# Eight-core graph kernel: GpSimd and ScalarE order around the step loop, transposed key rows, and TensorE order of the last step

**Profile.** How to read it: one execution, slowest core, us unless ns; L and a number is a source line. 1 busy time by engine, 2 the same in 40 slices (tenths; PEclk the granted TensorE clock), 3 DMA queues, 4 the chain that set the end, 5 groups by cost and what they waited for, 6 DMA issues and landing times.

```text
span 366.9 us, 5488 instructions; the slowest of 8 cores (360.4 to 366.9 us)
## 1 busy us (share of the span) xinstructions
PE 319.7 (87%) x1812; PEld 256.7 (70%) x1812; DVE 229.7 (63%) x690; ACT 232.6 (63%) x454; POOL 194.8 (53%) x184
## 2 busy tenths in 40 slices
PE   7869799888898799868999999999999999973970
PEld 6334344554656689757999898989888988973860
DVE  1578984998579556291695279248905891692156
ACT  1299767877936774768469657954994697532410
POOL 1033632338065800672556956793699469639532
PEclk9989999999999699999999999999999999995995
DMA  6939962117140100000100010010000000000101
GB/s 182 266 97 175 263 225 57 57 31 167 34 109 8 58 3 0 2 0 7 53 0 2 4 55 1 3 57 2 0 2 1 2 0 3 1 1 2 57 0 57
DMA packets 10572, 18.72 MB, mean 51 GB/s; under 512 B 1840, under 2 KB 3760, under 8 KB 10544
## 3 DMA queue, kind: packets, MB, share of 16 engines
q1 hardware_dynamic: 10544, 18.38, 18.7%
HBM read 17.33 MB, written 1.05 MB: 50 GB/s over the span
## 4 chain that ended last, share of the span: by engine, by line
PE 28%; DVE 20%; POOL 17%; issue 7%; ACT 7%; POOLq 0%; DVEq 0%; ACTq 0%
POOL x_state L523 5%; POOL x_state L526 5%; PE ps_c L1572 4%; DVE scrap L801 4%; POOL g_lo L512 4%; PE ps_d L1527 4%; PE ps_d L1449 3%; PE ps_d L1572 3%; PE ps_a L1553 2%; DVE wt_a L826 2%; PE ps_c L1527 2%; DVE scrap L740 2%; POOL w_lo L508 2%; DVE stats_q L840 2%; PE ps_c L1470 2%
## 5 line engine op out<-in xcount | busy, mean ns | idle before, releaser
L512 POOL TENSOR_TENSOR g_lo<-elu_t,g_hi 128x512 fp32r<-128x512 f32 x48 | 60.8, 1288 | 18.6 <-ACT elu_t L1207 18.6
L1207 ACT ACTIVATE g_hi<-ps_a,ffb 128x512 fp32r<-128x512 f32 x36 | 25.3, 703 | 38.4 <-PE ps_a L1558 38.4
L517 POOL TENSOR_TENSOR rstd_q<-var_q,half 128x2 f32<-128x2 f32 (+1 forms) x27 | 19.8, 735 | 54.0 <-DVE var_q L847 54.0
L1553 PE MATMUL ps_a<-h_hi,w_hi 128*128 128x256 f32 (+1 forms) x96 | 34.0, 365 | 1.3 <-ACT elu_t L1207 1.3
L492 POOL TENSOR_SCALAR wt_bc<-wt_bc,inv 128x512 f32<-128x512 f32 x20 | 15.1, 777 | 33.7 <-DVE inv L691 33.7
L1553 PE MATMUL ps_a<-h_hi,w_lo 128*128 128x256 f32 (+1 forms) x96 | 32.0, 344 | 0.0
L1207 ACT ACTIVATE elu_t<-ps_a,ffb 128x512 f32<-128x512 f32 x36 | 25.1, 697 | 5.3 <-POOL g_lo L512 5.3
L1572 PE MATMUL ps_d<-w_hi,g_lo 128*128 128x256 f32 x96 | 19.8, 288 | 8.5 <-POOL g_lo L512 8.1
L1558 PE MATMUL ps_a<-h_lo,w_hi 128*128 128x256 f32 (+1 forms) x96 | 25.1, 343 | 0.0
L492 POOL TENSOR_SCALAR wt_a<-wt_a,inv 128x512 f32<-128x512 f32 x12 | 8.5, 722 | 29.8 <-DVE inv L687 19.0
L508 POOL TENSOR_TENSOR w_lo<-w_stage,w_hi 128x512 fp32r<-128x512 f32 x16 | 21.3, 1360 | 2.2 <-DVE shift_q L834 2.2
(11 more groups left out here) (197 smaller groups left out, 978.0 us busy)
## 6 DMA issues: line engine op xcount, KB each, us to landing
w_stage<-in_ff_w SPq DMA_DIRECT2D x16, 256.0 KB, 7.2
w_stage<-in_adjT SPq DMA_DIRECT2D x8, 256.0 KB, 8.1
adj_in<-in_adj SPq DMA_DIRECT2D x8, 256.0 KB, 3.7
adj_in<-in_ff_w SPq DMA_DIRECT2D x8, 256.0 KB, 2.7
xT<-in_xT SPq DMA_DIRECT2D x2, 512.0 KB, 5.7
wg<-in_gat_w SPq DMA_DIRECT2D x2, 512.0 KB, 6.8
x<-in_x SPq DMA_DIRECT2D x2, 512.0 KB, 11.2
out<-x SPq DMA_DIRECT2D x4, 256.0 KB, 2.2
```

The costliest lines, as they stand in the source:

```text
L512: nc.gpsimd.tensor_tensor(g_lo[:, c, :], whole[:, c % 2, :], g_hi[:, c, :].bitcast(F32), ALU.subtract).then_inc(q_glo, 1)
L517: nc.gpsimd.tensor_tensor(rstd[:, which, cols], var[:, which, cols], half[:, cols], ALU.pow)\
L1207: nc.scalar.activation(out, ff_bank(c), ACT.Gelu, bias=ffb[:, l * FB + c:l * FB + c + 1]).then_inc(q_gelu, 1)
L1553: nc.tensor.matmul(out, w1(w, l, k, c), h_hi[:, k, nodes], start=(k == 0 and w is w_hi), stop=False)
```

**Starting point.**

| | before |
|---|---|
| median of 3 runs | 368.36 us |
| the profiled execution's own time | 368.6 us |
| its span (slowest core, core 4) | 366.9 us; the cores 360.4 to 366.9 |
| TensorE busy | 319.7 us (87%) |
| TensorE busy in 160 to 200 us | 37.8 of 40 |
| TensorE busy in 200 to 320 us | 118.5 of 120, granted clock 1.00 |
| TensorE busy in 320 to 367 us | 27.1 of 47, granted clock 0.79 |
| VectorE, ScalarE, GpSimd busy | 63%, 63%, 53% |

**Computes.**

```python
# x: (16 graphs, 512 nodes, 256); adj: (16, 512, 512)
def gat_layer(x, mask, W, a_src, a_dst, bias, concat): ...   # two of these: 4 heads of 128, then 1 of 256
x = layernorm(x + gat(x))
y = x
for l in range(3):
    scores = leaky_relu(si[:, :, None] + sj[:, None, :] + attn_b[l])      # si, sj = y @ attn_w[l] halves
    agg = softmax(where(mask, scores, -inf)) @ y
    h = layernorm(y + agg, g1[l], beta1[l])
    ff = gelu(h @ W1[l] + b1[l]) @ W2[l] + b2[l]                           # 256 -> 1024 -> 256
    y = layernorm(h + ff, g2[l], beta2[l])
out = layernorm(x + y)
```

**Patch.** GpSimd: `gat_inverse_deviation(1)` stands ahead of the loop instead of behind the second `gelu_lo` of step 0. The last step is written out apart: `residual_h(q, 0)` and `residual_h(q, 1)` stand behind `gelu_lo` of chunks 5 and 7 instead of ahead of chunk 0, and the inverse deviations have other places. ScalarE: the table for Gelu is loaded ahead of the loop. TensorE: `key_row` and `row_two` use a transpose of the broadcast column instead of a product with the identity. In the last step, the second products of f = 1 stand at the end, all but chunk 0 of them behind the last one of f = 0, where chunks 0 to 3 had stood in the loop. The steps 0 to 4 are otherwise as before.

```diff
@@ -565,37 +565,43 @@
             pool.wait_ge(q_b1r, 1)
 
 
-            for q in range(STEPS):
-                more = q + 1 < STEPS
+            gat_inverse_deviation(1)
+            for q in range(STEPS - 1):
                 if q:
                     inverse_deviation(1, second_half, q_var2, 2 * q, q_rstd2)
-                if not more:
-                    residual_h(q, 0)
-                    residual_h(q, 1)
                 for c in range(HALF):
                     gelu_lo(q, c)
-                    if q == 0 and c == 1:
-                        gat_inverse_deviation(1)
                 if q and layer(q - 1) < L - 1:
 
                     pool.wait_ge(q_shift, 2 * (q + 1) + 2)
                     next_x(q - 1, 0)
                     next_x(q - 1, 1)
-                if more:
-                    residual_h(q, 0)
-                    residual_h(q, 1)
-                else:
-                    inverse_deviation(2, all_nodes, q_var3, 2, q_rstd3)
+                residual_h(q, 0)
+                residual_h(q, 1)
                 gelu_lo(q, HALF)
                 split_lo(late_pieces(q))
-                if more:
-                    inverse_deviation(0, first_half, q_var1, 2 * q + 3, q_rstd1)
+                inverse_deviation(0, first_half, q_var1, 2 * q + 3, q_rstd1)
                 for c in range(HALF + 1, HALF + 3):
                     gelu_lo(q, c)
-                if more:
-                    inverse_deviation(0, second_half, q_var1, 2 * q + 4, q_rstd1)
+                inverse_deviation(0, second_half, q_var1, 2 * q + 4, q_rstd1)
                 gelu_lo(q, HALF + 3)
                 inverse_deviation(1, first_half, q_var2, 2 * q + 1, q_rstd2)
+
+
+            q = STEPS - 1
+            gelu_lo(q, 0)
+            gelu_lo(q, 1)
+            inverse_deviation(1, second_half, q_var2, 2 * q, q_rstd2)
+            gelu_lo(q, 2)
+            gelu_lo(q, 3)
+            gelu_lo(q, 4)
+            inverse_deviation(2, all_nodes, q_var3, 2, q_rstd3)
+            gelu_lo(q, 5)
+            residual_h(q, 0)
+            gelu_lo(q, 6)
+            gelu_lo(q, 7)
+            residual_h(q, 1)
+            inverse_deviation(1, first_half, q_var2, 2 * q + 1, q_rstd2)
             inverse_deviation(2, first_half, q_var3, 2 * B - 1, q_rstd3)
             inverse_deviation(1, second_half, q_var2, 2 * STEPS, q_rstd2)
             inverse_deviation(2, second_half, q_var3, 2 * B, q_rstd3)
@@ -1316,6 +1322,7 @@
 
 
             act.wait_ge(q_small, 16 * SMALL)
+            load_table(ACT.Gelu)
             for q in range(STEPS):
                 more = q + 1 < STEPS
                 early = range(HALF if q else HALF + 1)
@@ -1381,8 +1388,8 @@
                 if b == 0:
                     pe.wait_ge(s_top, NB * (k - 1))
                 for i in range(NB):
-                    mm = nc.tensor.matmul(row_of(k)[:, i * P:(i + 1) * P], xl2[:, i, D + 1:D + 2].to_broadcast([P, P]),
-                                          ident[:], start=True, stop=True)
+                    mm = nc.tensor.transpose(row_of(k)[:, i * P:(i + 1) * P],
+                                             xl2[:, i, D + 1:D + 2].to_broadcast([P, P]), ident[:])
                 mm.then_inc(s_row, 1)
 
             def project(b, i):
@@ -1489,8 +1496,8 @@
                 if q == 0:
                     pe.wait_ge(s_top, NB * (UNIT_OF_HEAD[-1] + 1))
                 for i in range(NB):
-                    mm = nc.tensor.matmul(ps_turn[:, 0, i * P:(i + 1) * P], col[:, graph(q), 1, i:i + 1].to_broadcast([P, P]),
-                                          ident[:], start=True, stop=True)
+                    mm = nc.tensor.transpose(ps_turn[:, 0, i * P:(i + 1) * P],
+                                             col[:, graph(q), 1, i:i + 1].to_broadcast([P, P]), ident[:])
                 mm.then_inc(q_row, 1)
 
             def turn_weights(q, tiles):
@@ -1652,31 +1658,40 @@
                 for c in range(HALF - 1):
                     second_product(q, c, 0)
                     second_product(q, c, 1)
-                    if more and c == (0 if q else 1):
+                    if c == (0 if q else 1):
                         key_row(q + 1)
                     first_product(q, c + 4)
-                if more:
-                    turn_weights(q + 1, range(0, 3))
+                turn_weights(q + 1, range(0, 3))
                 second_product(q, HALF - 1, 0)
                 second_product(q, HALF - 1, 1)
-                if more:
-                    turn_weights(q + 1, range(3, NB))
-                    attend(q + 1)
+                turn_weights(q + 1, range(3, NB))
+                attend(q + 1)
                 first_product(q, FB - 1)
                 for c in range(HALF, FB - 1):
                     second_product(q, c, 0)
-                if more:
-                    turn_n(q + 1, 0)
-                    for c in range(HALF, HALF + 2):
-                        second_product(q, c, 1)
-                    turn_n(q + 1, 1)
-                    second_product(q, FB - 1, 0)
-                    for c in range(HALF + 2, FB):
-                        second_product(q, c, 1)
-                else:
-                    second_product(q, FB - 1, 0)
-                    for c in range(HALF, FB):
-                        second_product(q, c, 1)
+                turn_n(q + 1, 0)
+                for c in range(HALF, HALF + 2):
+                    second_product(q, c, 1)
+                turn_n(q + 1, 1)
+                second_product(q, FB - 1, 0)
+                for c in range(HALF + 2, FB):
+                    second_product(q, c, 1)
+
+
+            q = STEPS - 1
+            for f in range(2):
+                for c in range(3):
+                    first_product(q, c, (f,))
+            first_product(q, 3)
+            for c in range(HALF):
+                second_product(q, c, 0)
+                first_product(q, c + 4)
+            for c in range(HALF, FB - 1):
+                second_product(q, c, 0)
+            second_product(q, 0, 1)
+            second_product(q, FB - 1, 0)
+            for c in range(1, FB):
+                second_product(q, c, 1)
 
 
 _INS = ("x", "xT", "adj", "adjT", "gat_w1", "gat_w1T", "att1T", "gat_b1T", "gat_w2", "att_src2", "att_dst2",
```

**Predicted.** The prediction took TensorE, all but never idle from 200 to 320 us, to bound the kernel until the last step's g_lo wait. Savings of 11.7 + 3.4 + 2.5 = 17.6 us gave 350.8 us, range 346.5 to 356.5.

**Effect.** The edit saved 4.0% of the run time.

The kernel after takes 352.87 us against 368.36 us, a ratio of 0.960 with a 95% interval of 0.956 to 0.964. A second measurement, beside the last experiment, gave 0.961 (0.958 to 0.964).

A forecast was written before the change was run, and what follows sets the result against it.

The forecast's parts named there:

- The last step: Final step: residuals behind chunks 5 and 7 start the first g_lo near 326 us instead of 334.92, saving 11.7 us.
- TensorE never waits long: Final step: with the residuals moved, TensorE's 8.1 us wait for the first g_lo goes and no long wait follows.
- g_lo at 1.24 us each: Final step, GpSimd: eight g_lo of 1.24 us, one residual and two powers, the last g_lo ending near 340.3 us.
- The loop's start: Step 0: Gelu table load in ScalarE's idle time and an earlier power end TensorE's 1.26 and 2.12 us waits; 3.4 us.
- Carried on by a busy TensorE: From step 0 onward: the 3.4 us saved there reaches the end because TensorE is all but never idle.
- The key rows: TensorE: transposes drop 4 passes of about 0.125 us, 0.5 us a row; five rows inside the busy loop give 2.5 us.
- Counting nothing for the rows ahead of the loop: Ahead of the loop: three rows stand beside waits, so their shorter transposes were counted as no gain.
- The forecast's way to no gain: Final step: short g_lo waits bring TensorE's lower clock, 22 us of products nearly double, about 367 us; within 2% given 0.04.

The follow-up runs named there:

- the last experiment: The whole change, but with both residuals of the final step behind the eighth g_lo: 352.6 us, 0.959 of the kernel before.

**Why the prediction came out right, and where its steps missed.**

The forecast was 350.8 us (346.5 to 356.5), a gain of 17.6 us; the kernel takes 352.87 us, a gain of 15.5 us (14.4 us in a second measurement). The direction, the place and the order of size held. The main cause is GpSimd's order in the last step: with nothing but that reordered, the kernel took 356.3 us, 0.973 of the kernel before measured beside it, and the last stretch, from VectorE's residual of step 4's second half to its last instruction, fell from 38.5 to 28.3 us.

That the total came within 2.1 us is in part luck. The sum had three terms, 11.7, 3.4 and 2.5 us; inside the loop the traces show 8.6, 2.8 and 1.6 to 1.7 us, 13.0 us in all. The rest of the measured gain belongs to no term of the forecast.

- **The last step, forecast 11.7 us, measured 8.6.** The mechanism held: g_lo no longer queues behind two residuals, and TensorE's 8.1 us wait with half the clock behind it is gone. The step that failed is "TensorE never waits long". It waits 2.5 us for the seventh g_lo, behind a residual of 2.6 us on GpSimd's list, and on 15 of the 16 cores in two profiles it then runs for some 4 us at the lower of its two clock levels (on core 7 the granted clock was 0.57 over four microseconds; 1.2 GHz for most of them). With both residuals behind all g_lo, the stretch was 28.3 us instead of 29.9 on all cores. That is 1.6 us of the miss, and it is the lower clock's: the one core that had the same wait and kept its clock took 28.3 us too.
- **The other 1.5 us of it: g_lo at 1.24 us each.** The forecast had eight g_lo, a residual and two powers from about 326 to 340.3, 14.3 us. On core 0 of the kernel after they took 15.6 us (317.18 to 332.75). Of the 1.3 us more, 1.1 is one g_lo that took 2.35 us while VectorE added two inputs of 128x1024. It is the last of three that together took 4.85 us, where three of 1.24 us would have taken 3.7 (the row stands behind this list). No run took the overlap away.
- **TensorE's new order in the last step: nothing gained.** The 11.7 us were reckoned with both orders, TensorE's and GpSimd's, and did not say which earned them. With GpSimd's order alone the last stretch was 28.3 us, with both 28.4. The eighth g_lo sets the first half's end either way. In the whole change the new order seems to cost: the wait of 2.5 us that the lower clock followed is there only with it, 0.32 us without. The whole change with TensorE's old order was not run.
- **The loop's start, forecast 3.4 us, measured 2.8.** This is the power made and the Gelu table loaded ahead of the loop. Both waits of TensorE went (1.26 and 2.1 us). "Carried on by a busy TensorE" failed: with this part alone VectorE reached step 1's key row 4.3 us earlier, and step 1 gave 1.5 us back. Two VectorE instructions of 0.16 us took 1.30 and 1.18 us in the whole change, because they now stand beside GpSimd's residual and a g_lo. On the two cores where the first of them missed it, step 1 was 1.1 to 1.2 us shorter. The forecast had no term for work that two engines do at the same time.
- **The key rows, forecast 2.5 us for five, measured 1.6 to 1.7.** A row fell from 1.16 to 0.65 us, the 0.5 us that I had reckoned, but with the transposes alone a step of the loop became only 0.35 us shorter. Most of the other 0.15 us went into waiting: TensorE was idle 0.46 us a step before and 0.59 us after, mostly for a g_lo. In the whole change the stretch up to step 1's key row is 0.5 us shorter than with the loop's start alone, step 1 shows nothing of it, and the steps behind it give 1.2 us. Counting nothing for the rows ahead of the loop was right as far as the spread of the cores lets one see.
- **The forecast's way to no gain** (half the clock through the whole last step, 367 us) came true in small: for some 4 us, at 1.6 us.
- **What the stages leave over.** They add up to 13.0 us on the median core; the slowest core gained 14.4 in the second measurement. No run tells why the cores lie closer together, and it may be chance.

The parts add up to the whole: GpSimd's order in the last step alone took 10.2 us off its stretch, the loop's start alone gave 2.8 and the transposes alone 1.6 us; less the 1.6 us of the lower clock that is 13.0 us.

The row of the three g_lo, core 0 of the kernel after:

```profile
320.49 4.85 POOL L512 TENSOR_TENSOR g_lo<-elu_t,g_hi 128x512 fp32r<-128x512 f32 x3
```

**What to carry to other kernels.**

Put what the next engine waits for ahead of what nobody wants yet, on every engine, and check the last pass of a loop separately: there the order that hid a residual behind other work has nothing left to hide it. After taking a wait away, walk the list of the engine that caused it once more, as its next item can stand just as badly. When work on VectorE moves in time, ask what GpSimd does at its new place: a tiny instruction can cost eight times its length, as 0.16 us became 1.30 us here. And a wait can be free by itself and still cost by the lower clock behind it.

**What the runs showed of the hardware.**

VectorE and GpSimd hold each other up in both directions, and small shapes are not spared: beside GpSimd's work a VectorE instruction of 128x4 with two inputs in SBUF went from 0.16 to 1.30 us and four normalisations of 128x256 from 1.39 us in the kernel before to 5.27 us; and beside VectorE's addition of 128x1024 one g_lo of GpSimd went from 1.29 to 2.35 us.

The four normalisations, before (core 4) and after (core 0), with GpSimd idle and busy beside them:

```profile
340.90 1.39 DVE L851 TENSOR_SCALAR x<-x,mv_q,rstd_q 128x256 f32<-128x256 f32 x4 [8.39 <-POOL rstd_q L517]
```
```profile
326.35 5.27 DVE L857 TENSOR_SCALAR x<-x,mv_q,rstd_q 128x256 f32<-128x256 f32 x4 [2.16 <-POOL rstd_q L517]
```

They cost nothing here, because VectorE still waited 3.2 us behind them for the first half's sum.

The same 2.5 us wait of TensorE for the seventh g_lo was followed by half the clock on 15 of 16 cores of the whole change, but on one of 8 when only the last step was changed. The one core of the whole change that kept its clock at the end is also the one that had kept it in step 1. The kernel before shows the same within one profile: behind the 2.1 us wait for the key row's column the granted clock was 1.00 on core 0 (155 to 158 us) and 0.53 on core 1 (156 to 159 us), where the row took 2.07 us instead of 1.16; the row was lengthened in this way on five of the eight cores. So a wait of 2.1 to 2.5 us may or may not bring the lower clock. The Trainium skill, "TensorE: Matmul & The Clock Gate", section "What's actually happening", says that the window over which activity is watched is free-running and does not reset when a kernel starts. That would let the same wait fall well or badly, and it fits that cores differ. Why nearly all cores of one kernel agree, no run here tells.
